# Two-stage layer on one core: five gate and up blocks from eight block products in place of seven, operands split from the PSUM banks, and normalising one tile later

### What does this kernel compute?

```python
# x: (2, 1024, 512) fp32; attention weight (512, 512) with a mask of 32x32 blocks; w1, w3: (1792, 512); w2: (512, 1792)
w_masked = weight * elem_mask                       # a block counts where its mask sums to more than 0
x = layernorm(x + einsum('bsk,nk->bsn', x, w_masked))
def binary(w, base):
    d = w - base
    return base + mean(abs(d)) * sign(d)            # the mean is over the whole matrix
W1, W2, W3 = binary(w1, mean_w1), binary(w2, mean_w2), binary(w3, mean_w3)
h = silu(x @ W1.T) * (x @ W3.T)                     # gate and up
x = layernorm(x + h @ W2.T)
```

### What does the change do?

- The first five blocks (three of the first pair, two of the second) are computed as four quadrants of two block products each, straight into their four banks: 8 block products of 6 matmuls, with no sums behind them; silu and the multiplication read the banks. A21 of those units has a place of its own.
- The token blocks B11, B12, B21, B22 are split straight from the turned banks (high part by ScalarE, low part by VectorE, one 128x512 block at a time), in the new order `X_FILLS`, one turn per tile from tile 5 on. A second fp32 copy is kept for the sums.
- The sums T1 to T4 move from GpSimd to VectorE, over both halves at once (128x1024), and behind the first three blocks; they are first read in the sixth and seventh block. S1 to S4 are left out for units 0 and 1.
- The last four W3 pieces and the difference of unit 2 move from GpSimd to VectorE.
- The first product uses four banks in place of three, and ScalarE normalises tile t-1 where it normalised tile t.
- W2's second reading loads two column blocks at once (1 KB runs in place of 512 B), and a few W2 and h steps around the last blocks change place.

```diff
+PLAIN_BLOCKS = 5
+PLAIN_PARTS = {Q11: ("a11", "b11", "a12", "b21"), Q22: ("a21", "b12", "a22", "b22"),
+               Q21: ("a21", "b11", "a22", "b21"), Q12: ("a11", "b12", "a12", "b22")}
-X_FILLS = ("b11", "b12", "b21", "b22")
+X_FILLS = (("b11", 0), ("b21", 0), ("b11", 1), ("b21", 1), ("b12", 0), ("b22", 0), ("b12", 1), ("b22", 1))
+FILL_AFTER_TILE = {5: 0, 6: 1, 7: 2, 8: 3, 9: 4, 10: 5, 11: 6, 12: 7}
-POOL_PIECES = [(W1, 0), (W1, 2), (W1, 4), (W1, 6), (W3, 3), (W3, 4), (W3, 5), (W3, 6)]
-DVE_PIECES = [(W1, 1), (W1, 3), (W1, 5), (W3, 0), (W3, 1), (W3, 2)]
+POOL_PIECES = [(W1, 0), (W1, 2), (W1, 4), (W1, 6)]
+DVE_PIECES = [(W1, 1), (W1, 3), (W1, 5), (W3, 0), (W3, 1), (W3, 2), (W3, 3), (W3, 4), (W3, 5), (W3, 6)]
-TURNED_AHEAD, BUILT_AHEAD, SPLIT_AHEAD, H_AHEAD = 9, 10, 7, 3
+TURNED_AHEAD, BUILT_AHEAD, SPLIT_AHEAD, H_AHEAD = 8, 10, 6, 3
...
-        w2_raws = [at(f"w2_raw_{n}", (Y_AT, R_AT)[n], [P, W2_SLOTS // 2, 2, KC, P], FP32) for n in range(2)]
+        w2_raws = [at(f"w2_raw_{n}", (Y_AT, R_AT)[n], [P, W2_SLOTS // 4, 2, KC, 2 * P], FP32) for n in range(2)]
+        x1_of_banks = at_banks + xb[2:]
...
             # GpSimd, after each tile of the first product
-            def x1_sums(p, kk):
...
-                if t == 9:
-                    x1_sums(0, 0)
-                if t == 11:
-                    x1_sums(0, 1)
-            subtract_piece(W3, 5)
-            subtract_piece(W3, 6)
-            x1_sums(1, 0)
-            x1_sums(1, 1)
...
             # ScalarE
+            def x1_parts(p, n):
+                which, kk = X_FILLS[n]
+                src = x1_banks[p][n % 2][:]
+                act.wait_ge(x1_turned[p], n + 1)
...
+                copy(x_ops[p][:, B_AT[which], kk, HI, :], src, x1_hi[p])
+                slot, half = KEPT_AT[which]
+                copy(x_raw[p][:, slot, kk, half, :], src, x1_kept[p])
...
+                if t in FILL_AFTER_TILE:
+                    x1_parts(0, FILL_AFTER_TILE[t])
                 if t == 14:
-                    sums_hi(0, 1)
-                    w_copy(0)
-                    w_hi(0)
-                if t == 15:
-                    w_hi_rest(0)
-                normalise(t)
+                    plain_upper(0)
+                if t >= 1:
+                    normalise(t - 1)
...
             # VectorE
-            def blocks_lo(p, kk):
...
-            def sums_lo(p, kk):
...
+            def x1_lower(p, n):
+                which, kk = X_FILLS[n]
+                o = x_ops[p][:, B_AT[which], kk]
+                dve.wait_ge(x1_hi[p], n + 1)
+                dve.wait_ge(x1_kept[p], n + 1)
+                dve.tensor_tensor(o[:, LO, :], x1_banks[p][n % 2][:], o[:, HI, :].bitcast(FP32), ALU.subtract).then_inc(x1_lo[p], 1)
...
+                if step == T_SUM1:
+                    dve.tensor_tensor(t1_lo, t1_lo, t1_hi, ALU.subtract).then_inc(done, 1)
...
+                if k == 0:
+                    build_rows(2, 1)
+                    build_rows(2, 0)
+                    subtract(W3, 5)
+                    w_sums(2)
+                    plain_lower(2)
+                    subtract(W3, 6)
+                if k == 1:
+                    x1_lower(1, 0)
+                    mean_abs(W3)
+                    build_rows(1, 1)
+                    build_rows(1, 0)
+                    x1_lower(1, 1)
+                    plain_lower(1)
+                    x1_lower(1, 2)
+                    x1_lower(1, 3)
...
                 if k == 3:
-                    sums_lo(1, 1)
+                    t_part(0, T2_LO)
+                    build_rows(3, 1)
+                    build_rows(3, 0)
+                    t_part(0, T1_LO)
+                    t_part(0, T3_LO)
+                    t_part(0, T4_LO)
+                    t_part(1, T_SUM3)
+                    t_part(1, T_SUM1)
+                    t_part(1, T_SUM2)
+                    t_part(1, T_SUM4)
+                    plain_lower_rest()
...
             # TensorE
-                if t >= 3:
-                    pe.wait_ge(normed, t - 2)
+                if t >= 4:
+                    pe.wait_ge(normed, t - 3)
                 for c in range(KC):
-                    done = product(at_banks[t % 3][:], lambda l: xT[:, t % 2, l, c * P:(c + 1) * P],
+                    done = product(x1_of_banks[t % 4][:], lambda l: xT[:, t % 2, l, c * P:(c + 1) * P],
...
+            def multiply_plain(k, q):
+                u, p = unit_of(k), pair_of(k)
+                a1, b1, a2, b2 = PLAIN_PARTS[q]
+                claim_bank(k, q)
+                if k == first_block_of(u) and q == Q11:
+                    pe.wait_ge(plain_lo, plain_steps(u, PLAIN_A1))
+                if k in (0, 3) and q == Q11:
+                    pe.wait_ge(x1_lo[p], 4)
+                if k in (0, 3) and q == Q22:
+                    pe.wait_ge(x1_lo[p], 8)
...
+                for a, b in ((a1, b1), (a2, b2)):
+                    for kk in range(2):
+                        done = product(out_banks[q][:], lambda l: lhs(a, l, kk), lambda r: x_ops[p][:, B_AT[b], kk, r, :],
+                                       a == a1 and kk == 0, a == a2 and kk == 1)
+                done.then_inc(part_done, 1)
+            for k in range(PLAIN_BLOCKS):
+                for q in range(4):
+                    multiply_plain(k, q)
+                    if k == 0 and q == 1:
+                        turn_unit(2)
+                    if k == 1:
+                        turn_x1(1, q)
+                    if k == 1 and q == 0:
+                        sum_abs(W3)
+                    if k == 1 and q == 1:
+                        turn_unit(1)
+                    if k == 2:
+                        turn_x1(1, 4 + q)
+                    if k == 4 and q == 0:
+                        turn_unit(3)
```

More of the change, by code:

```diff
@@ L145, in nth, with plain, parts_before, sums_before @@
     return MADE.index(u)
+def plain(k):
+    return k < PLAIN_BLOCKS
+def parts_before(k):
+    return sum(len(PLAIN_PARTS) if plain(i) else N_PARTS for i in range(k))
+def sums_before(k):
+    return SUMS * max(0, k - PLAIN_BLOCKS)
+def act_steps(u, step):
+    return 1 if u == 2 else 1 + A_ACTS * (u - 3) + step
+def w_steps(u, step):
+    return step if u == 2 else 4 + A_STEPS * (u - 3) + step
+def plain_steps(u, step):
+    return 3 * PLAIN_UNITS.index(u) + step
 def q_of(i, half):
@@ L266, in build @@
         w2p_loaded, w2p_diffed, w2p_summed = [sem(f"w2p_loaded_{r}") for r in range(W2_RING)], sem("w2p_diffed"), sem("w2p_summed")
-        w2_loaded, w2_diffed, w2_signed = [sem(f"w2_loaded_{r}") for r in range(W2_SLOTS)], sem("w2_diffed"), sem("w2_signed")
+        w2_loaded, w2_diffed, w2_signed = [sem(f"w2_loaded_{r}") for r in range(W2_SLOTS // 2)], sem("w2_diffed"), sem("w2_signed")
         w2_built, w2_turned, w2_hi, w2_lo = sem("w2_built"), sem("w2_turned"), sem("w2_hi"), sem("w2_lo")
@@ L394, in _ @@
                 if k == 21:
-                    for j in range(4):
-                        load_w2(j)
+                    load_w2(0)
+                    load_w2(1)
                 if k == 22:
-                    load_w2(4)
-                    load_w2(5)
+                    load_w2(2)
                 if k == 24:
-                    load_w2(6)
-                    load_w2(7)
+                    load_w2(3)
                     for j in range(3):
@@ L405, in _ @@
                 if k == 26:
-                    for j in range(8, 12):
-                        load_w2(j)
+                    load_w2(4)
+                    load_w2(5)
                 if k == 27:
-                    for j in range(12, 14):
-                        load_w2(j)
+                    load_w2(6)
                     for j in range(3, 6):
@@ new lines, in t_upper @@
+            def t_upper(p, step):
+                o, r = x_ops[p], x_raw[p]
+                if step == T2_HI:
+                    act.wait_ge(t_step[p], T_SUM4)
+                    copy(o[:, T2, :, HI, :], r[:, T1, :, HI, :], t_hi[p])
+                if step == T1_HI:
+                    act.wait_ge(t_step[p], T2_LO)
+                    copy(o[:, T1, :, HI, :], r[:, T1, :, LO, :], t_hi[p])
+                if step == T3_HI:
+                    act.wait_ge(part_done, parts_before(max(k for k in range(PLAIN_BLOCKS) if pair_of(k) == p) + 1))
+                    copy(o[:, T3, :, HI, :], r[:, T4, :, HI, :], t_hi[p])
+                if step == T4_HI:
+                    act.wait_ge(t_step[p], T3_LO)
+                    copy(o[:, T4, :, HI, :], r[:, T4, :, LO, :], t_hi[p])
@@ new lines, in plain_upper @@
+            def plain_upper(u):
+                i = nth(u)
+                b2, b1 = turn_banks[2 * (i % 2)], turn_banks[2 * (i % 2) + 1]
+                o = w_ops[:, u % W_SLOTS]
+                act.wait_ge(w_turned, 2 * i + 1)
+                if u == 1:
+                    act.wait_ge(abs_summed, PIECES + 2 + 1)
+                if u == 2:
+                    copy(w_ops_raw[:, 2, A21, LO, :], b2[:, 0:HALF], w_act)
```

(164 more changed lines are left out.)

356 lines of the change are left out of this document (184 added, 172 removed).

### What does the profiler show before the change?

How to read it: one execution, slowest core, us unless ns; L and a number is a source line. 1 busy time by engine, 2 the same in 40 slices (tenths; PEclk the granted TensorE clock), 3 DMA queues, 4 the chain that set the end, 5 groups by cost and what they waited for, 6 DMA issues and landing times.

```text
span 573.4 us, 6548 instructions
## 1 busy us (share of the span) xinstructions
PE 518.9 (91%) x2366; PEld 423.6 (74%) x2366; DVE 356.9 (62%) x540; ACT 211.0 (37%) x346; POOL 157.4 (27%) x177
## 2 busy tenths in 40 slices
PE   4998946875899999999999999997599999999996
PEld 3787734753687888888888788885488888888884
DVE  5556764649488777776777687764956445253322
ACT  2376556752333344235334522517245032050000
POOL 1665884066004233033022131104000111010101
PEclk9999969996899999999999999999799999999999
DMA  9996562031436344534532382557638074470000
GB/s 310 387 387 236 220 201 93 2 145 49 153 117 209 109 153 161 178 118 160 178 121 77 130 242 93 159 171 197 189 120 297 37 244 160 111 276 37 37 19 37
DMA packets 60064, 90.61 MB, mean 158 GB/s; under 512 B 4737, under 2 KB 23169, under 8 KB 60033
## 3 DMA queue, kind: packets, MB, share of 16 engines
q1 hardware_dynamic: 60032, 90.20, 46.8%
HBM read 67.11 MB, written 23.07 MB: 157 GB/s over the span
## 4 chain that ended last, share of the span: by engine, by line
PE 73%; DVE 11%; POOL 6%; ACT 5%; issue 3%; DMA 1%; SPq 0%; POOLq 0%; DVEq 0%; ACTq 0%
PE attn L1105 51%; PE x_turned L1105 18%; PE turned L1099 2%; DVE x_ops L854 2%; PE x_turned L1099 1%; DVE h L955 1%; POOL minus_mean L471 1%; POOL rstd L475 1%; ACT shared_pieces L570 1%; DMA attn_mask<-L_attn_mask 1%; POOL shift L478 1%; POOL w_pieces L481 1%; DVE stats L818 1%; ACT h L665 1%; POOL x_ops_raw L502 1%
## 5 line engine op out<-in xcount | busy, mean ns | idle before, releaser
L1105 PE MATMUL attn<-x_ops,w_ops 128*128 128x512 f32 x840 | 211.5, 400 | 16.9 <-DVE w_ops L873 5.9
L1105 PEld LDWEIGHTS attn<-x_ops,w_ops 128*128 128x128 f32 x840 | 158.4, 192 | 52.9 <-issue 15.2
L1105 PE MATMUL attn<-w_split,h_split 128*128 128x512 f32 x504 | 119.3, 394 | 0.0
L1105 PEld LDWEIGHTS attn<-w_split,h_split 128*128 128x128 f32 x504 | 95.5, 190 | 19.8
L1105 PE MATMUL x_turned<-x_ops,w_ops 128*128 128x512 f32 x336 | 87.7, 397 | 5.5 <-DVE sums L936 3.3
L1105 PEld LDWEIGHTS x_turned<-x_ops,w_ops 128*128 128x128 f32 x336 | 63.1, 190 | 20.2 <-DVE sums L936 4.0
L481 POOL TENSOR_TENSOR w_raw<-w_raw 128x1024 f32<-128x1024 f32 x13 | 33.6, 2588 | 147.4 <-DMA w_raw<-L_ffn_mean_w 147.4
L539 ACT ACTIVATE h_split<-h_split_raw 128x512 fp32r<-128x512 f32 x56 | 33.6, 628 | 56.4 <-DMA h_split_raw<-h_scratch 55.7
L1105 PE MATMUL attn<-attn_weight_split,x_split 128*128 128x512 f32 x192 | 49.8, 410 | 4.1 <-DVE x_split L815 4.1
L539 ACT ACTIVATE sums<-attn 128x512 f32<-128x512 f32 x28 | 16.5, 589 | 97.6 <-PE attn L1105 97.6
L473 POOL TENSOR_TENSOR var_eps<-moments,epsilon 128x1 f32<-128x1 f32 x32 | 8.6, 269 | 156.3 <-DVE moments L822 156.3
(11 more groups left out here) (113 smaller groups left out, 573.8 us busy)
## 6 DMA issues: line engine op xcount, KB each, us to landing
h_scratch<-h SPq DMA_DIRECT2D x56, 256.0 KB, 2.4
h_split_raw<-h_scratch SPq DMA_DIRECT2D x56, 256.0 KB, 6.1
w_raw<-L_ffn_w SPq DMA_DIRECT2D x14, 512.0 KB, 4.5
w_raw<-L_ffn_mean_w SPq DMA_DIRECT2D x14, 512.0 KB, 5.6
x<-L_attn_data SPq DMA_DIRECT2D x16, 256.0 KB, 7.7
x_scratch<-x_rows SPq DMA_DIRECT2D x16, 256.0 KB, 6.8
y<-x_scratch SPq DMA_DIRECT2D x16, 256.0 KB, 7.5
out<-y SPq DMA_DIRECT2D x16, 256.0 KB, 2.0
```

Source lines behind the costliest of these rows:

```text
L1105: done = pe.matmul(dst, lhs(l), rhs(r), start=first and n == 0, stop=last and n == 2, skip_group_check=onto_read)
```

### How fast was the old version?

| | |
|---|---|
| median of 3 runs | 575.09 us (574.61 to 579.30) |
| the profiled execution | 575.27 us, its span in the trace 573.4 us |
| granted TensorE clock, mean | 0.969 |
| busy, share of the span | PE 518.9 us (91%), DVE 356.9 (62%), ACT 211.0 (37%), POOL 157.4 (27%) |
| chain that ended last | PE 73%, DVE 11%, POOL 6%, ACT 5% |

### What happened to the run time?

Run time went down by 6.9%.

The changed kernel takes 535.73 us, the median of 4 runs (535.25 to 537.74); the kernel before took 575.04 us on the same chip. The ratio is 0.9308, with a 95% interval of 0.9258 to 0.9358: 39.3 us faster. The profiled execution has a span of 533.4 us (573.4 us before), at a mean granted clock of 0.999 (0.969 before).

The account below looks back on a forecast made before the run. The prediction took TensorE to bound the kernel where it is fed, with idle time and a lowered clock from 60 to 150 us. Gains of 18 + 6 less 6.8 us (17), and 2 us, took 575 to 556 us, range 546 to 567.

Parts of the forecast that it names:

- Two thirds of the idle time, 18 us, come back.: From 60 to 150 us TensorE idles 27.6 us; two thirds of that, 18 us, was expected back.
- the 5.9 us wait: TensorE's wait for VectorE on the first unit's low part, named among the idle time from 60 to 150 us.
- the 4.1 us wait: TensorE's wait for VectorE's sums of products behind long splits of the second pair's tokens, from 60 to 150 us.
- Most of the clock loss, 6 us, comes back.: From 60 to 150 us the lowered clock costs TensorE an estimated 8 us; 6 us of it was expected back.
- The eighth products add 6.8 us on TensorE's path.: In five blocks, one more block product of 6 matmuls each, 1.36 us per block, adds 6.8 us.
- Longer DMA runs give back about 2 us around W2's second reading.: From 380 to 420 us TensorE idles 9.6 us; longer DMA runs should give back about 2 us.
- The way to the other side: VectorE late for second pair and fourth block; idle time only moves, 6.8 us added, 582 us; slower by over 1%: 0.05.

### Why was the prediction wrong: the direction and the place were right, the terms for the gain were too small?

The forecast was 556 us (546 to 567), faster; measured were 535.7 us against 575.0, ratio 0.931, twice the gain forecast.

**What bounds the kernel.** The forecast said that TensorE sets the time and that the gain is its idle time from 60 to 150 us, 27.6 us, with the clock that falls in it. That held. The idle time of the whole span fell from 54.5 to 18.0 us, and the mean granted clock rose from 0.969 to 0.999. In the forecast's own terms the two traces give: idle time from 60 to 150 us 27 us (forecast 18), idle time around W2's second reading 8.6 us (forecast 2), idle time elsewhere 1 us (forecast nothing), busy time lost to the lower clock 10.3 us (forecast 6), less 6.8 us for the added products (forecast 6.8). That makes the 40.0 us between the spans, where the forecast had 19.

**The main cause.** The first five blocks run without the token sums, without product sums and, for two units, without weight sums; at the same time GpSimd is relieved of its long subtractions and ScalarE normalises one tile later. Relieving GpSimd pays only together with the rest. With GpSimd's work (four pieces of W3, one unit difference, the token sums) put back, the kernel took 556.9 us, 21.1 us more. With that work moved to VectorE in the kernel before and nothing else changed, it took 578.8 us, 3.6 us more than before by the ratio: VectorE, with the product sums still to do and the token sums wanted ahead of the first products, stayed the one that TensorE waits for. With normalising put back to each tile's own turn it took 543.5 us, 8 us more. Those parts overlap, so their prices are not to be added. By the marks in the traces the first block starts 10.7 us earlier and the sixth block's third product 30.6 us earlier. How much the eight-product form alone is worth, with every other part in place, was not tried, and a part of the 21.1 us comes from where GpSimd's work was put, ahead of the difference of the third of the 14 units of weights, for which TensorE then waited 11.1 us. Apart from all this, the order of W2's steps around the last blocks gives 8.5 us, told below.

**"Two thirds of the idle time, 18 us, come back."** This step failed by size: of 27.6 us idle, 0.7 were left. The estimate kept a third of the waits for VectorE, since the token sums come to it. But the two longest waits were not for work that VectorE had too much of. The first block, which starts behind the 5.9 us wait, needed weights that ScalarE had to copy first, and ScalarE had just stood 4.35 us for a layernorm step of GpSimd. Ahead of the 4.1 us wait VectorE itself stood idle for 5.42 us, until ScalarE had split the second pair's tokens (both rows from the kernel before; in brackets the idle time and what ended it):

```profile
78.40 0.78 ACT L554 ACTIVATE x_rows<-attn,shift,rstd 128x512 f32<-128x512 f32 x1 [4.35 <-POOL shift L478]
...
127.82 2.73 DVE L849 TENSOR_TENSOR x_ops<-x_ops_raw,x_ops 128x1536 fp32r<-128x1536 f32 x1 [5.42 <-ACT x_ops L539]
```

The changed kernel normalises a tile later, and splits each token block as it is turned. And where VectorE was at work, its load was not what its busy time showed: GpSimd slowed it. Ahead of a wait of 3.3 us of TensorE in the third block, one of VectorE's splits of 128x2048 took 4.51 us, and the same instruction later, with GpSimd idle, 2.29 us (the timeline of the kernel before, first GpSimd's, then VectorE's):

```profile
131.64 6.76 POOL L481 TENSOR_TENSOR w_raw<-w_raw 128x1024 f32<-128x1024 f32 x2
131.67 4.51 DVE L854 TENSOR_TENSOR x_ops<-x_ops_raw,x_ops 128x2048 fp32r<-128x2048 f32 x1
...
143.32 2.29 DVE L854 TENSOR_TENSOR x_ops<-x_ops_raw,x_ops 128x2048 fp32r<-128x2048 f32 x1
```

Work taken off GpSimd thus gave VectorE time back, and the same sum cost 1.2 us on VectorE in place of 2.4 us on GpSimd. Putting just the token sums back on GpSimd, late and with nobody waiting for them, cost 8 us, with VectorE's instructions on two SBUF operands up to three and a half times as long meanwhile (4.99 against 1.42 us). Splitting from the banks helps in the same way: such a split, with one operand in PSUM, took 0.69 us beside a sum of GpSimd and 0.69 us without. How much of the 9 us that the forecast missed here is this slowing and how much the shorter way to the operands stays open. The two lengths of the split, 4.51 and 2.29 us, stand in the trace of the kernel before, and the forecast took neither into the sum. The Trainium skill says why in "SBUF — State Buffer", section "Who interferes with whom": a VectorE instruction with two SBUF inputs contends with a GpSimd instruction that reads SBUF, and one with at most one SBUF input, outside the 2-port perf modes, does not. The traces agree (3.40 against 1.22 us with two operands in SBUF; 0.41 against 0.42 us with one in a bank).

**"Most of the clock loss, 6 us, comes back."** Right in kind, low in size: TensorE's busy time fell by 3.5 us with 6.8 us of matmuls added, 10.3 us in all. About 2 of them lay around the second reading of W2, where the clock was 0.91 and the forecast had no clock term: with the W2 part put back TensorE was busy for 517.6 us in place of 515.4. The other 8 are all of the 8 us that the forecast had estimated for the first part, of which it counted 6.

**"The eighth products add 6.8 us on TensorE's path."** They take that time, but the kernel without the eighth products is only 1.5 us faster over these blocks by the trace (533.6 us against 535.7 in all, with intervals that overlap). Most of the other 5 us become waits for VectorE. As TensorE's work the term was right; as what the time would fall by without these products it was too large by 5 us.

**"Longer DMA runs give back about 2 us around W2's second reading."** This step failed in size and in mechanism. The W2 part is worth 8.5 us (544.2 us with it put back). With only the 512 B runs put back the kernel took 535.0 us, no difference that the intervals show. The places of W2's loads, turns, builds and splits made the gain: TensorE no longer comes to a turn before its rows are built. Before, it had stood 9.6 us at four turns of W2, each time until VectorE had built the rows (9.1 us with the W2 part put back). The forecast had credited the loads, which did not end TensorE's waits in that stretch.

**The way to the other side.** It was that VectorE, with the token sums and four more pieces of W3, becomes late for the second pair, at 582 us. It did not happen: TensorE waited 2.3 us from 60 to 160 us, with VectorE busy 42.5 of the 50 us from 100 to 150. In the kernel before with only GpSimd's work moved (578.8 us), TensorE did wait longer for the second pair's splits, 3.8 and 2.1 us in place of 2.1 and 1.0.

### What carries over to other kernels?

Where TensorE idles in a warm-up stage, ask which operands the first products need at all; a form with more arithmetic and fewer operands can be nearly free if the engine that prepares them is the one that is late (here 1.5 us for 6.8 us of products). Price a move between VectorE and GpSimd by what each does to the other's instructions on two SBUF operands, not by busy time alone, and test it together with what it is to feed: here the same move cost 3.6 us in one kernel and gave 21.1 us in the other. Before crediting a DMA change, read which engine ended the waits at that place.

### What did the runs show of the hardware that was not expected?

- GpSimd and VectorE slow each other on subtractions with both operands in SBUF. With GpSimd at its sums, VectorE's 128x1024 difference took 3.40 us (1.22 us alone) and two 128x512 builds 4.99 us (1.42 us alone). GpSimd's sum of 128x1024 took 2.4 us undisturbed and 3.38 us beside VectorE's splits and builds, and a one-column layernorm step of GpSimd 2.24 us beside a split of VectorE in the kernel before, 0.19 us otherwise.
- The length of the DMA runs, 512 B or 1 KB, for the 14 column blocks each of W2 and of its mean did not show in the time (535.0 against 535.7 us).
- With TensorE's idle stretches gone the granted clock stayed at its upper level (2.4 GHz) in every window shown of the changed kernel; in the kernel before it had a mean of 0.83 to 0.91 in the windows where TensorE idled for a quarter to a third of the time.
